# Broadcast of the cumulative decays: bf16 products of a three-part split in place of fp32 products

### What is the reference?

```python
gk = log_sigmoid(x @ Wgk + bgk) / 16           # one number per token and head
gc = cumsum(gk, axis=-1)                       # within a chunk
dec = gc[..., :, None] - gc[..., None, :]
A = einsum('bhntd,bhnsd->bhnts', q, k)
A = A * where(mask, exp(where(mask, dec, 0.0)), 0.0)
o = A @ v + (q * exp(gc)) @ S                  # S: the state carried from chunk to chunk
```

### What does the change do?

The decays, scaled by -1/16, are split by VectorE into three bf16 parts whose sum is the fp32 value to within rounding; `gcb` multiplies each part with the 0/1 triangle `maskbf` in bf16 and adds the three in PSUM. `split` runs right behind `softplus`.

```diff
+        g3 = sb("g3", 12, BF16)
+        g3r = sb("g3r", 4, F32)
...
             def gcb(n):
                 e.wait_ge(s["v_gs"], n + 1)
+                e.wait_ge(s["v_g3"], n + 1)
                 for h in range(NHEAD):
-                    i = e.matmul(T0f[:, cs(h)], gsp[:, h:h + 1].broadcast_to([128, 128]), utri[:, :],
-                                 start=True, stop=True)
+                    for part in range(3):
+                        i = e.matmul(T0f[:, cs(h)], g3[:, 4 * part + h:4 * part + h + 1].broadcast_to([128, 128]),
+                                     maskbf[:, :], start=(part == 0), stop=(part == 2))
                 i.then_inc(s["p_gcb"], 1)
...
+            def split(n):
+                e.drain()
+                e.tensor_scalar(g3[:, 0:4], gsp[:, :], -1.0 / 16, None, ALU.mult, ALU.bypass)
+                e.drain()
+                e.scalar_tensor_tensor(g3r[:, :], gsp[:, :], -1.0 / 16, g3[:, 0:4], ALU.mult, ALU.subtract)
+                e.scalar_tensor_tensor(g3[:, 4:8], gsp[:, :], -1.0 / 16, g3[:, 0:4], ALU.mult, ALU.subtract)
+                e.drain()
+                e.tensor_tensor(g3[:, 8:12], g3r[:, :], g3[:, 4:8], ALU.subtract).then_inc(s["v_g3"], 1)
...
             softplus(0)
+            split(0)
             cumdecay(0)
...
                 if n < NT:
                     softplus(n)
+                if n < NT:
+                    split(n)
                 og(t, 1)
```

More of the change, by code:

```diff
@@ L35 @@
         "x_in", "o0_out", "o1_out", "o2_out", "v_init", "v_wo",
-        "p_gk", "a_sp1", "v_sp", "p_gc", "v_gs", "a_dec", "p_gcb", "a_eq", "v_dm", "a_d", "v_dd",
+        "p_gk", "a_sp1", "v_sp", "v_g3", "p_gc", "v_gs", "a_dec", "p_gcb", "a_eq", "v_dm", "a_d", "v_dd",
         "p_q", "a_q", "p_k", "v_k", "p_qt", "a_qt", "p_kt", "a_kt", "v_kd", "v_qs",
```

### What did one profiled run look like?

How to read it: one execution, slowest core, us unless ns; L and a number is a source line. 1 busy time by engine, 2 the same in 40 slices (tenths; PEclk the granted TensorE clock), 3 DMA queues, 4 the chain that set the end, 5 groups by cost and what they waited for, 6 DMA issues and landing times.

```text
span 1122.2 us, 18484 instructions; the slowest of 8 cores (1092.9 to 1122.2 us)
## 1 busy us (share of the span) xinstructions
PE 927.1 (83%) x5462; PEld 475.0 (42%) x5570; DVE 557.0 (50%) x1386; ACT 434.6 (39%) x865; POOL 269.6 (24%) x316
## 2 busy tenths in 40 slices
PE   3976999999999999999999953897979979998200
PEld 1432454455555555555555421453544535554000
DVE  1231766766557655755566544242433424333486
ACT  1212555555454545454545520221221222221276
POOL 6000112123201110111011115243342424221482
PEclk9996999999999999999999975898998989998755
DMA  9999999999999999991100746136392662218396
GB/s 132 168 181 172 124 125 120 114 132 133 131 142 105 129 140 127 106 130 43 30 29 1 251 148 211 58 94 226 108 351 83 202 216 66 61 45 355 105 282 231
DMA packets 49279, 157.28 MB, mean 140 GB/s; under 512 B 14304, under 2 KB 14560, under 8 KB 46624
## 3 DMA queue, kind: packets, MB, share of 16 engines
q0 software_dynamic: 34640, 110.43, 57.1%
q1 hardware_dynamic: 14544, 45.67, 12.2%
HBM read 342.98 MB, written 60.56 MB: 360 GB/s over the span
## 4 chain that ended last, share of the span: by engine, by line
PE 53%; DMA 11%; ACT 9%; DVE 9%; issue 9%; DVEq 3%; ACTq 3%; POOL 1%; another core or an unknown queue 1%; POOLq 0%; SPq 0%
PE PA L447 16%; PE PA L562 6%; PE PD L765 5%; PE PC L764 5%; DMA BIG<-wit,WORK 5%; DMA WORK<-x 4%; PE PA L742 3%; PE T L415 3%; PE PA L740 3%; PE PB L742 3%; PE PB L740 3%; ACT WORK L839 2%; DMA BIG<-wq 2%; DVEq L980 1%; ACT BIG L945 1%
## 5 line engine op out<-in xcount | busy, mean ns | idle before, releaser
L447 PE MATMUL PA<-BIG,xptm 128*128 128x512 bf16 x1491 | 359.5, 386 | 44.8 <-DMA BIG<-wq 19.4
L447 PEld LDWEIGHTS PA<-BIG,xptm 128*128 128x128 bf16 x1536 | 147.2, 100 | 208.6 <-issue 60.0
L562 PE MATMUL PA<-BIG,WORK 128*128 128x512 bf16 x494 | 121.7, 386 | 1.4 <-issue 0.6
L765 PE MATMUL PD<-BIG,WORK 128*128 128x512 bf16 x312 | 118.2, 379 | 2.6 <-ACT WORK L940 1.6
L349 POOL TENSOR_SCALAR WORK<-iota_s,pk 128x128 bf16<-128x128 bf16 x32 | 19.5, 611 | 380.6 <-DVE pk L1132 379.7
L936 ACT ACTIVATE WORK<-WORK 128x1024 bf16<-128x1024 f32 x39 | 41.2, 1057 | 179.8 <-DVE WORK L1319 157.2
L764 PE MATMUL PC<-BIG,WORK 128*128 128x512 bf16 x292 | 110.7, 379 | 0.0
L366 POOL DMA_INDIRECT BIG<-wot,WORK x39 | 38.6, 990 | 190.0 <-DVE WORK L1334 189.1
L740 PE MATMUL PA<-BIG,WORK 128*128 128x512 bf16 x151 | 63.8, 422 | 17.6 <-DMA BIG<-wit,WORK 17.6
L1333 DVE TENSOR_TENSOR WORK<-PC,BIG 128x512 bf16<-128x512 f32 x39 | 27.0, 692 | 85.5 <-PE PD L765 85.5
L940 ACT ACTIVATE WORK<-T 128x1024 bf16<-128x1024 bf16 x39 | 39.9, 1023 | 75.6 <-PE T L415 75.6
(11 more groups left out here) (219 smaller groups left out, 1575.6 us busy)
## 6 DMA issues: line engine op xcount, KB each, us to landing
wit<-win POOLq DMA_DIRECT2D x8, 2048.0 KB, 123.4
wot<-wout POOLq DMA_DIRECT2D x8, 2048.0 KB, 136.5
yrow<-WORK SPq DMA_DIRECT2D x39, 256.0 KB
out<-BIG SPq DMA_DIRECT2D x16, 512.0 KB
WORK<-x SPq DMA_DIRECT2D x15, 512.0 KB, 13.4
BIG<-wit SPq DMA_DIRECT2D x3, 2304.0 KB, 11.3
BIG<-wot SPq DMA_DIRECT2D x3, 2304.0 KB, 17.9
xptm<-xt POOLq DMA_DIRECT2D x16, 256.0 KB, 56.1
```

The source lines that it names most:

```text
L447: i = e.matmul(dst, x_chunk(n, c), W[:, base + cs(c, 512).start:base + cs(c, 512).stop], start=(c == 0), stop=(c == 7))
L562: i = e.matmul(PAH[half], ogT[:, cs(cc)], W3[:, cc * 1024 + half * 512:cc * 1024 + half * 512 + 512], start=(cc == 0), stop=(cc == 15))
L765: i = e.matmul(PD[:, :], hc, wout_of(j, c * 1024 + 512, 512), start=(c == 0), stop=(c == 7))
```

### What were the times without the change?

| what | value |
|---|---|
| three timed runs | 1158.81 us (median), 1127.22, 1265.87 |
| profiled execution: time / span of its slowest core | 1123.77 us / 1122.2 us |
| TensorE matmul busy (PE) | 927.1 us, 83% of the span |
| VectorE busy (DVE) | 557.0 us, 50% |
| ScalarE busy (ACT) | 434.6 us, 39% |
| chain that ended last: PE / ACT / DVE / issue | 53% / 9% / 9% / 9% |

### What happened to the run time?

Run time stayed within half a per cent, up by 0.5%.

| what | before | after |
|---|---|---|
| median time | 1127.22 us (15 runs) | 1133.28 us (15 runs) |
| profiled execution: time / span of its slowest core | 1123.77 / 1122.2 us | 1131.67 / 1130.0 us |
| attention, tile 0 to tile 15 (median of 8 cores) | 535.0 us | 540.9 us |

The ratio of the times is 1.005, with a 95% interval of 1.0032 to 1.0068. That is 3.6 to 7.7 us of 1127.22 us: slower, by more than the measurement is uncertain, and by less than 2%. Four of the 15 runs before and one of the 15 after lie 28 us or more above the rest of theirs; the ratio leaves them out, the medians don't. The last row of the table is counted from the first masking on VectorE (`mask(0,0)`) to that of tile 15 (`mask(15,0)`), in the profiled execution. Single tiles are shown of each execution's slowest core, core 6 before and core 2 after, where no other core is named.

A forecast was written before the change was run, and what follows sets the result against it. The prediction took each tile to be bound by a chain of waits through VectorE and ScalarE back to TensorE. Against +1.5 to +3 us from VectorE stood 0 to -4.5 us from TensorE; forecast 1129 us beside 1127.22 us, range 1117 to 1160.

The forecast's parts named there:

- TensorE gains up to about 0.3 us per tile: On TensorE, twelve bf16 products (0.7 to 1.0 us) replace four fp32 ones issued as eight passes (1.08 us of loads).
- Nearly all of it turns into waiting: TensorE's 0.3 us per tile becomes waiting, since the chain through VectorE and ScalarE returns to TensorE only at its end.
- The split takes about 0.8 us: On VectorE, four operations of 4 columns and three drains, at 0.23 us per dependent step, take about 0.8 us.
- It pushes the scaling of the second head (og(t,1)) by 0.1 to 0.2 us per tile: VectorE idles 0.67 us ahead of og(t,1), so the split delays it and its chain only slightly: +1.5 to +3 us.
- The sum: Over 15 tiles, +1.5 to +3 us from VectorE against 0 to -4.5 us from TensorE; 1129 us expected.
- The way to the other side: Full 0.8 us VectorE delay per tile plus equal TensorE gaps: 24 us, 1151 us; slower by over 2%: 4%.

### Why the prediction had the right mechanism and too small a cost

The change made the kernel 0.5% slower: 1133.28 us beside 1127.22 us, ratio 1.005 (1.0032 to 1.0068), some 5.6 us. The main cause is the split of the decays on VectorE: four small operations and three drains (points at which VectorE waits for its own earlier operations), behind the softplus of the decays. It stands ahead of the piece that scales the second head's output (og(t,1)), on a path from VectorE over ScalarE back to TensorE that sets the length of each tile. The stretch from softplus to that piece became 6.8 us longer over the 15 tiles that have it (t = 0 to 14). With the products put back to fp32 and the split kept, the ratio stayed at 1.0056; with the bf16 products and the split left out after the first tile, so that later tiles get the first one's decays, it was 0.9994; with the same split one step later on VectorE, where that engine idles over 1 us, 1.0003; with the split done twice, 1.016.

The prediction's steps:

- **TensorE gains up to about 0.3 us per tile.** Right in kind, 0.16 us in size: from the first weight load of these products to that of the next product it is 0.83 us in place of 0.99 us. A single load takes 98 ns in bf16 and 190 ns in fp32 (means of core 6). The Trainium skill, "TensorE: Matmul & The Clock Gate", section "Weight-path perf modes", says that the fast weight load is on for 128 weights of a type other than FP32. The trace agrees, also where the weights are one column repeated 128 times, as they are in these products: 98 ns beside 190 ns.
- **Nearly all of it turns into waiting.** Right. With the bf16 products and without the split the kernel took 1126.5 us, no change, while TensorE's wait for ScalarE's eviction of q grew from 4.5 to 5.7 us in seven tiles of one core. With the split in place it was 5.6 us with fp32 products and 6.8 us with bf16 ones.
- **The split takes about 0.8 us.** Right: it adds 0.83 us to the stretch where nothing absorbs it, and 0.80 us for a second one in a row.
- **It pushes the scaling of the second head (og(t,1)) by 0.1 to 0.2 us per tile; over 15 tiles +1.5 to +3 us.** This is the step that failed: the term measured 6.8 us. The 0.67 us of idle time that should absorb the split was read in one tile, t = 10, and taken for all. Where VectorE had that slack and nothing else came in, the push was indeed 0.16 to 0.17 us (t = 2, 6, 9, 12, 13). But in t = 3, 4 and 5 VectorE is late for another reason, rows of `x` still coming from memory, and in t = 0 it comes late from a wait of 2.2 us for ScalarE ahead of the first head: og(t,1) waited 0 us before (median of the cores; 0.2 us in t = 5), and the stretch grew by 0.83 us in each of the four, 3.3 us together (in t = 0 nearly all of it came back elsewhere in the tile, which grew by 0.11 us). t = 1 had 0.56 us of slack and grew by 0.28 us. t = 8 and 14 had 0.26 and 0.33 us and grew by 0.53 and 0.65 us, of which 0.37 and 0.35 us came back just ahead. In t = 7, 10 and 11 a pause of 0.2 to 0.3 us that belongs to no operation now falls into the split; they grew by 0.41, 0.47 and 0.34 us.
- **The sum.** Set against 0 to -4.5 us from TensorE, the forecast was 1129 us, about 2 us over before. With the measured terms it is +6.8 us from the split's stretch and about 0 from TensorE, and +5.9 us in the attention as a whole. The time of 1133.28 us lies in the range of 1117 to 1160 us, but that range was wide for another reason, the scatter of the three times before; that it holds the time says nothing for this step.
- **The way to the other side**, late masks opening further gaps of as much again (1151 us), didn't happen. Its first half, the full 0.8 us of delay, came true in four tiles of 15; but the delay is passed on once, not doubled (6.8 us in the stretch, 5.9 us in the attention). Even the split done twice gave 1147.07 us.

The trace shows where the 0.83 us go: two of the split's operations with no drain between them start 0.08 us apart, while a drain makes it 0.23 to 0.26 us. So most of it is the ordered steps, and merging independent ones would save little. The Trainium skill, "VectorE: DVE Perf Modes", section "Rules for kernel authors", advises for chained operations to reduce their number rather than the semaphores. For this split the trace limits that: the one operation without a drain ahead of it is 0.08 us of the 0.83 us. The same page of the Trainium skill says in its section "The DRAIN you can't avoid" that the next operation does not start until the pipeline is empty, and that one that is not held starts earlier. The trace shows the second case: the operation without a drain ahead of it starts at 464.37 while the record of the one before runs from 464.29 for 0.16 us.

What stays open: in t = 4 and 5 the tiles became longer by 1.2 to 1.5 us, more than the split's 0.83 us. These tiles also wait for rows of `x` and varied by over a us between the cores before the change; tile 5 was longer by about 1 us without the split too. No run isolated that. Nor does a run explain the 0.4 us by which the attention with the split and fp32 products was longer than that of the changed kernel.

### What carries over to other kernels?

Idle time ahead of an instruction is slack only in the tiles where it was read: ask for that gap in every tile, at the start of the kernel above all, before it is set against an added cost. Work taken off an engine that waits for others anyway gives nothing, and small ordered operations put on the path it waits for cost their full length; here the same split cost 0.5% in one place and nothing measurable one step later. If an added piece must go on a busy path, look for a gap whose end another engine sets in all tiles: ahead of the third head's scaling it was 1.14 us or more in 14 of the 15 tiles and 0.43 us in the first. A piece that comes late for its own reader there need not cost anything either: TensorE then waited up to 0.7 us for the parts in some tiles, and the attention took 535.2 us beside 535.0 us.

### What did the runs show of the hardware that was not expected?

VectorE makes pauses that belong to no operation: idle time of 0.3 to 0.45 us ended by "issue", that is, by nothing that the profile shows, at the same instruction on the cores compared. After the change one stands in the split at t = 10 (L983, 0.41 us of idle time on core 2, 0.38 us on core 1), and the next ones at L1145 and L1118 in the following tiles, at 461.3, 494.7 and 527.9 us of core 1. In the kernel before they stood elsewhere: at 381.0 us in softplus, at 414.7 us in L1132.

They come by count and not by time. Core 2 after, from the first of them behind the start on: 164.6, 278.0, 345.9, 464.3, 497.8 and 530.9 us. Counted with the drains and waits, which the trace records too, 513, 255, 513, 128 and 129 VectorE records lie between them, close to multiples of 128; in the kernel before it is 127, 131, 639, 127, 639 and 257 (core 6). At the multiples without one VectorE mostly waited for another engine just there, which can hide a pause (core 2: 1.14 us for ScalarE at 246.1 us, 0.79 us at 373.6 us). So instructions added anywhere ahead move all later pauses, and whether one costs anything depends on whether it meets idle time. They shift single tiles by up to 0.37 us in both directions (with the bf16 products and no split, t = 12 took 0.34 us more and t = 13 0.36 us less than before), and there they nearly cancel over the kernel (attention 534.8 us beside 535.0 us). Their cause wasn't tried.
